# A two-layer transformer kernel: the order of normalisations, transposes and down products in the first and the last pass

**Profile.** How to read it: one execution, slowest core, us unless ns; L and a number is a source line. 1 busy time by engine, 2 the same in 40 slices (tenths; PEclk the granted TensorE clock), 3 DMA queues, 4 the chain that set the end, 5 groups by cost and what they waited for, 6 DMA issues and landing times. The chain is left out here.

```text
span 634.6 us, 15675 instructions; the slowest of 8 cores (628.5 to 634.6 us)
## 1 busy us (share of the span) xinstructions
PE 564.3 (89%) x6338; PEld 351.3 (55%) x6338; DVE 482.5 (76%) x1165; ACT 371.8 (59%) x697; POOL 179.9 (28%) x222
## 2 busy tenths in 40 slices
PE   1989899999999999999998474799899899899885
PEld 1553435555555465555536233657767768767774
DVE  5659899999999999999901997657657667657735
ACT  2663367767777777777793146256656656656640
POOL 3424401333333333320000360062062072062011
PEclk9999999999999999999997695699999999999999
DMA  6547311473334733260002000000000000000000
GB/s 194 177 77 184 102 38 35 112 76 97 71 81 120 77 97 95 57 142 3 2 3 83 2 0 1 1 2 1 1 1 1 2 1 1 2 1 1 2 9 33
DMA packets 25159, 31.45 MB, mean 50 GB/s; under 512 B 7332, under 2 KB 21252, under 8 KB 25088
## 3 DMA queue, kind: packets, MB, share of 16 engines
q1 hardware_dynamic: 18676, 19.18, 11.7%
q0 software_dynamic: 4864, 10.41, 8.6%
q10 hardware_dynamic: 1548, 0.86, 0.5%
HBM read 24.93 MB, written 4.92 MB: 47 GB/s over the span
## 5 line engine op out<-in xcount | busy, mean ns | idle before, releaser
L578 DVE TENSOR_REDUCE max_part<-ps_ring 128x1 f32<-128x512 f32 (+1 forms) x384 | 237.0, 677 | 8.4 <-PE ps_ring L793 5.6
L725 ACT ACTIVATE x_in<-ps_s 128x730 f32<-128x730 f32 x128 | 93.0, 777 | 37.3 <-PE ps_s L836 37.0
L725 ACT ACTIVATE pe_in<-ps_s 128x730 f32<-128x730 f32 x128 | 92.8, 778 | 36.5 <-PE ps_s L836 35.7
L793 PE MATMUL ps_ring<-part 96*32 96x512 bf16 (+1 forms) x768 | 74.8, 380 | 0.4 <-DVE max_part L578 0.4
L793 PE MATMUL ps_ring<-k_stack,q_stack 96*32 96x512 bf16 (+1 forms) x768 | 71.2, 381 | 2.5 <-DVE max_part L578 2.4
L836 PE MATMUL ps_s<-q_stack,k_stack 98*32 98x365 bf16 x1024 | 63.9, 320 | 1.2 <-issue 1.2
L836 PE MATMUL ps_s<-part 98*32 98x365 bf16 x1024 | 63.1, 321 | 1.4 <-issue 0.7
L1687 ACT ACTIVATE lscores<-lscores,s_bias,s_scale 128x256 f32<-128x256 f32 x80 | 46.9, 588 | 10.5 <-DVE s_bias L1886 10.5
L853 PE MATMUL ps_o<-pe_in,v_pad 128*32 128x365 f32 x512 | 51.2, 469 | 0.5 <-ACT pe_in L725 0.5
L853 PE MATMUL ps_o<-x_in,v_pad 128*32 128x365 f32 x512 | 50.9, 469 | 0.0
L1516 PE MATMUL plu<-hn_t,w_sb 128*128 128x128 f32 (+1 forms) x280 | 46.8, 322 | 2.2 <-ACT hn_t L1707 1.3
(11 more groups left out here) (223 smaller groups left out, 1062.3 us busy)
## 6 DMA issues: line engine op xcount, KB each, us to landing
wqkv_sb<-in_L_ffn_wqkv POOLq DMA_DIRECT2D x24, 128.0 KB, 2.6
w_sb<-in_L_ffn_w POOLq DMA_DIRECT2D x16, 170.5 KB, 3.0
k_scratch<-part SPq DMA_DIRECT2D x9, 256.0 KB, 5.0
part<-k_scratch SPq DMA_DIRECT2D x8, 192.0 KB, 4.0
k_stack<-k_scratch SPq DMA_DIRECT2D x7, 192.0 KB, 3.5
w_sb<-in_L_ffn_w POOLq DMA_DIRECT2D x10, 128.0 KB, 2.3
pe_in<-in_const_pe SPq DMA_DIRECT2D x2, 512.0 KB, 10.1
wqkv_sb<-in_x SPq DMA_DIRECT2D x2, 512.0 KB, 10.1
```

Source lines behind the costliest of these rows:

```text
L578: nc.vector.reduce_max(max_part[0:b - a, slot, m:m + 1], use_bank(i)[0:b - a, :], AX_X).then_inc(ring_left, 1)
L725: nc.scalar.activation(probs[step % P_BUFS].rearrange("p (m c) -> p m c", m=2), ps_s[step % S_BUFS][:, :, 0:S_COLS], ACT.Exp, scale=DH1 ** ...
L793: mm = nc.tensor.matmul(use_bank(i)[lo:lo + n_cols, :], q_stack[u][0:PAIR_ROWS, at:at + n_cols], k_stack[u][0:PAIR_ROWS, m * MCOLS:(m + 1) ...
```

**Timings so far.**

| what | us |
|---|---|
| time, median of 3 (634.69 to 636.61) | 634.8 |
| the profiled execution's own time | 636.6 |
| its span on the slowest core, core 6 | 634.6 |
| spans of the 8 cores | 628.5 to 634.6 |
| busy over the span: TensorE / VectorE / ScalarE / GpSimd | 564.3 / 482.5 / 371.8 / 179.9 |
| pass 0: VectorE idle before the second tile's later half of scores (from 390.80) | 1.99 |
| pass 0: VectorE idle before it adds the first heads' output (from 408.09) | 5.95 |
| last pass: TensorE waits for o_t before FIRST_OF_LAST's output product (from 597.24) | 0.68 |
| last pass: TensorE waits for a copy before LAST's third pair of transposes | 0.33 |
| last pass: VectorE idle before it adds LAST's heads' output (from 605.26) | 5.21 |
| granted TensorE clock, 386 to 404 / 404 to 416 / 600 to 614 | 0.50 / 0.87 / 1.00 |

**Reference program.**

```python
x = L0_attn_x                                    # (2, 2048, 256)
x = x + layernorm(attn_ref(layernorm(x), ...))   # 16 heads, full softmax, first stage
x = x + layernorm(ffn_ref(layernorm(x), ...))    # the part below

for l in range(2):                               # inside ffn_ref
    q, k, v = split(shift_token(x) @ wqkv)       # 8 heads of 64
    q, k = rotary(l2norm(q) * qs, l2norm(k) * ks)
    x = x + local_attention(q, k, v) @ wo        # windows of 128, softmax over 256 keys
    h = layernorm(shift_token(x)) * lg + lb
    a, g = split(h @ w1 + b1)                    # 682 columns each
    x = x + (a * gelu(g)) @ w2 + b2
```

**Patch.** It reorders instructions; no instruction is added or taken away. In pass 0, VectorE scales the first tile's probabilities in two halves ahead of and behind the second tile's later scores, copies the transposes, scales the second tile's probabilities, and only then does the third group's norms. In the last pass, TensorE transposes LAST's first two pairs of heads ahead of FIRST_OF_LAST's output product. The final normalisation of the two tiles of the pass before moves from the end of VectorE's program to a place ahead of LAST's `add_heads`. FIRST_OF_LAST's down product goes between LAST's up products (FC is 6), and its addition and final normalisation go between LAST's last gated products. GpSimd's order follows.

```diff
@@ gpsimd
             deviation(FIRST_OF_LAST)
+            add_bias(FIRST_OF_LAST)
+            for t in ended(PASSES):
+                end_deviation(t)
+            add_bias(LAST)
+            deviation(LAST)
             for t in (FIRST_OF_LAST, LAST):
-                add_bias(t)
-            deviation(LAST)
-            for t in (*ended(PASSES), FIRST_OF_LAST, LAST):
                 end_deviation(t)
@@ tensor
             weigh(FIRST_OF_LAST)
+            turn_probs(LAST, [0, 1])
             mix_heads(FIRST_OF_LAST)
-            turn_probs(LAST)
+            turn_probs(LAST, [2, 3])
             shift_mid(FIRST_OF_LAST, PASSES)
...
             for i in range(FC - 1, 2 * FC):
                 up(PASSES, i)
-            for t in (FIRST_OF_LAST, LAST):
-                down(t, PASSES)
+                if i == FC + 2:
+                    down(FIRST_OF_LAST, PASSES)
+            down(LAST, PASSES)
@@ vector
             first_norm(2)
-            for part in range(2):
-                mask_scores(2, part)
-                shift_scores(2, part)
+            mask_scores(2, 0)
+            shift_scores(2, 0)
+            scale_probs(1, [0, 1])
+            mask_scores(2, 1)
+            shift_scores(2, 1)
+            scale_probs(1, [2, 3])
+            copy_probs_t(1)
+            scale_probs(2)
             mix_moments(2, y_of(2))
-            scale_probs(1, [0, 1])
             second_norm(2)
-            scale_probs(1, [2, 3])
             mix_moments(2, x1_of(2))
-            copy_probs_t(1)
             third_norm(2)
-            scale_probs(2)
             for t in pair_tasks(0):
                 add_heads(t)
...
             centre(FIRST_OF_LAST)
+            for step in (end_moments, end_norm):
+                for t in ended(PASSES):
+                    step(t)
             add_heads(LAST)
...
             for i in range(FC, 2 * FC):
                 gated(PASSES, i)
-            for step in (end_moments, end_norm):
-                for t in ended(PASSES):
-                    step(t)
-            for t in (FIRST_OF_LAST, LAST):
-                add_down(t)
-                end_moments(t)
-                end_norm(t)
+                if i == FC + 3:
+                    add_down(FIRST_OF_LAST)
+                    end_moments(FIRST_OF_LAST)
+                if i == FC + 4:
+                    end_norm(FIRST_OF_LAST)
+            add_down(LAST)
+            end_moments(LAST)
+            end_norm(LAST)
```

**Estimate beforehand.** The prediction took VectorE's order to set pass 0's end, with TensorE nearly always busy behind it. Its terms: 634.8 - 5.1 (pass 0) - 1.0 (early transposes) + 1.4 (delayed down product) = 630.1 us, range 628.4 to 631.8.

**Outcome.** The edit saved 1.1% of the run time.

The kernel takes 629.41 us (median of four runs, three of which lie at 627.78 to 630.06) against 635.08 us (the three runs that gave 634.8, and one more). The ratio to before is 0.9894 with a 95% interval of 0.9856 to 0.9932; on the 634.8 us of before that is 628.1 us, 625.7 to 630.5. The profiled execution took 630.06 us, its slowest core, core 2, 628.1. The run left over, in which two cores show a lower TensorE clock (0.93 against 0.97), took 648.65 us and is not in the ratio.

What follows compares the result with a forecast made beforehand.

Steps and rivals of the forecast that it cites:

- the prediction's first step: Pass 0, VectorE: the first tile's copies begin near 395.9 instead of 400.99, 5.1 us earlier, and everything behind moves along.
- The norms fit behind the scaling: Pass 0, VectorE: the moved norms, some 6 us with GpSimd's powers, fit into 5.95 us of idle before the heads' addition.
- The early transposes and the pause: Last pass: early transposes fill waits of 0.68 and 0.33 us, gaining 1.0; two normalisations, 3.2 us, fit a 5.21 us pause.
- The delayed down product: Last pass: FIRST_OF_LAST's down product, 2.75 us, and its normalisation delay LAST's gated products; 1.4 us lost, net 0.4.
- The clock in pass 0: If the granted clock rises only behind pass 0, its later work costs about 6 us more, 636 us; chance of slower 0.03.
- the base of its sum: Whole kernel: the sum starts from the 634.8 us of before and adds only terms for pass 0 and the last pass.

**Why the prediction was right in its mechanism and too small in its sum.**

The main cause of the gain is pass 0. VectorE no longer does the third group's norms before it copies the first tile's transposes, and half of that tile's scaling runs in VectorE's wait for the second tile's scores: the copies start 1.53 us behind those scores instead of 6.70, 5.17 us sooner. That was the prediction's first step (5.1 us). A kernel with the pass 0 part alone has the same 1.53 us, one with everything else has the 6.70.

The forecast was 630.1 us, 4.7 below before, with a range from 628.4; the ratio 0.9894 puts the time at 628.1, 0.3 below the range, and its interval (625.7 to 630.5) holds the forecast. Means of the eight cores in the two profiles, cut at the same events, show where the sum was off:

| stretch | before | after | difference | forecast |
|---|---|---|---|---|
| to the second stage's first addition (not touched) | 342.7 | 340.6 | -2.1 | 0 |
| to the first copy of pass 0 | 54.5 | 49.5 | -5.0 | -5.1 |
| to the next pass's normed tiles | 18.6 | 18.0 | -0.6 | 0 |
| passes 1 to 4 | 175.5 | 175.5 | 0.0 | 0 |
| last stage to LAST's down addition | 33.2 | 33.9 | +0.7 | +0.4 |
| to the end | 6.2 | 6.2 | 0.0 | 0 |
| span | 630.7 | 623.7 | -7.0 | -4.7 |

- The norms fit behind the scaling: right. They end just as the heads' addition begins (406.00 us on the slowest core), which costs nothing that the stretches behind it show.
- The early transposes and the pause: right. The norm of FIRST_OF_LAST comes 8.53 us after its weighing instead of 9.60, 1.07 us sooner (forecast 1.0), and the two earlier tiles' normalisations lie in VectorE's pause without delaying anything.
- The delayed down product: right in kind and nearly in size. From that norm to LAST's down addition took 23.61 us before. At full clock it is now 24.80, a loss of 1.19 us where 1.4 was forecast. The forecast's own steps add up to 1.24, so most of the difference is its rounding; beyond that, the inserted product shifts the next ones by 2.59 us (the distance of two such products before) instead of 2.75, and the last product takes 2.86 instead of 2.75. With the normalisation moved behind the last gated product the stage was 1.27 us shorter, the whole loss, so VectorE's normalisation holds TensorE up there.
- What that step did not have: on three of the eight cores, the slowest among them, the granted clock falls to 0.50 in the 2.27 us wait or just behind it, the product takes 4.3 to 4.5 us instead of 2.86, and the loss is 2.6 to 2.9 us instead of 1.19. With the normalisation moved behind, and a wait of 0.99 us, all eight cores kept the clock. The length of the wait does not decide this alone: in the kernel with the pass 0 part only, the clock fell earlier in the same stage, behind waits of 0.76 and 0.90 us, on eleven of sixteen cores. With product and normalisation left at the end the stage took 30.95 us, 2.4 to 4.1 less than in the kernel after: this part of the change, by itself, costs time.
- The clock in pass 0 was named as the way to a slower time, by rising only behind the pass. It rose inside the first weighing instead (3.21 us on the slowest core, 2.62 on core 6, against 3.58 before on core 6), which goes with the 0.6 us of the third line; on the one core where the weighing took 3.68 us that stretch was 19.1 us long.

The step of the prediction that failed is the base of its sum: it took the 634.8 us of before as fixed and added only the touched stages, so the attention stage stood in it at no change, without a reason. In the means the stages behind it moved by 4.9 us, close to the 4.7 forecast; the attention stage, which the change leaves alone, moved by 2.1. On the slowest cores (core 6 before, with its second stage starting at 345.84 us, and core 2 after, at 343.26) it gives 2.6 of the 6.5 us between the two spans, and the trace shows where. Core 6 before waited 1.30 and 1.18 us for two loads at the very start, and its first matmul began at 12.64 us; core 2 after had neither wait and began at 10.14. First VectorE and TensorE of core 6 before:

```profile
7.23 0.76 DVE L494 BATCH_NORM_STATS2 stats<-x_in 128x6 f32<-128x256 f32 x2 [1.30 <-DMA x_in<-in_x]
...
11.80 0.69 DVE L515 TENSOR_TENSOR hidden<-x_in,pe_in 128x512 f32<-128x512 f32 x1 [1.18 <-DMA pe_in<-in_const_pe]
...
12.64 2.05 PE L752 MATMUL ps_s<-ident,hidden 128*128 128x128 f32 x8 [12.64 <-DVE hidden L515]
```

TensorE of core 2 after:

```profile
10.14 2.05 PE L752 MATMUL ps_s<-ident,hidden 128*128 128x128 f32 x8 [10.14 <-DVE hidden L515]
```

In the means, 1.2 of the 2.1 us are waits of over 0.5 us that TensorE makes between 100 and 330 us, each ahead of a product of attention scores: 1.5 us a core before, on six cores, and 0.3 after, on two. About half of them are put down to the transfer of the row maxima, as the longest of before, on core 7; for the others the profile shows no releaser.

```profile
140.44 0.50 PE L836 MATMUL ps_s<-q_stack,k_stack 98*32 98x365 bf16 x8 [1.66 <-DMA q_stack<-max_rows]
```

A kernel with the last pass's part alone, run on two chips, had 1.1 and 0.1 us of these waits, and its second stage began at 342.3 and 340.1 us. So this swing needs no change of code, and as far as the traces go that part of the gain is luck. What makes the transfers late is not shown, nor whether the swing is as large in the executions without a trace; the slowest core of the three that count after took 628.1, 625.9 and 626.8 us. The swing hid the other miss, the clock's fall at the end, 1.4 us on the slowest core.

The Trainium skill, "TensorE: Matmul & The Clock Gate", section "What's actually happening", says that TensorE's slow clock is the default and that activity releases it. The traces agree: 0.50 (1.2 GHz) from 386 to 404 us before, among long waits, 1.00 (2.4 GHz) through the busy passes 1 to 4, and after the change a fall again at the last wait on three of eight cores.

**What to carry to other kernels.**

Look for work on the engine at the end of a chain that only a later stage needs, and put it behind the work the next engine waits for; both the moved amount (3.7 us of norms here) and the idle hole into which another piece fits (1.5 us of 1.99) are read from the timeline. Before a piece is moved into a dense stretch to "fill" it, follow what then comes later on the same engine: here one normalisation ahead of the last gated product lengthened a wait of the engine that sets the end from 0.99 to 2.27 us. Leaving that product and its normalisation at the end made the last stage 2.4 to 4.1 us shorter than the change has it. And a sum of touched stages is a forecast of the difference; the slowest of eight cores brings a swing of its own, some 2 us here, in waits for loads.

**What the runs showed of the hardware.**

A wait of 2.27 us, behind products at the full clock, goes with a fall of TensorE's granted clock to half on three of eight cores in one execution, so that twelve products took 4.3 to 4.5 us instead of 2.86; with a wait of 0.99 us at this place it fell on none of eight. Elsewhere in the same stage, in the order before the change, it fell behind two waits of 0.76 and 0.90 us on eleven of sixteen cores in two later executions, and on none of the eight of the first profile, with the same waits. What else decides is not shown; with the transposes moved ahead it fell there on none of forty cores.

In several of the experiments the granted clock stood at 0.81 on many cores from 430 to 500 us. The Trainium skill, "TensorE: Matmul & The Clock Gate", section "Seeing it yourself", tells of a current limit that puts a whole die of four cores at 13/16 of the clock while three of its cores run dense matmuls. 13/16 is 0.81, so the figure agrees; the extent does not. In the kernel with the down product left at the end, cores 0 to 5 stood at 0.81 and cores 6 and 7, of the die of cores 4 and 5, at 1.00. The stretch 430 to 500 us, core 5 and then core 6 (columns as in the stretches above, the granted clock before the last two):

```profile
430.00:500.00 70.00, 68.02 (x343) 50.47 (x342) 41.90 (x144) 38.62 (x94) 15.74 (x12) 0.81 0.00 1
430.00:500.00 70.00, 65.45 (x425) 49.88 (x422) 45.18 (x154) 40.65 (x106) 18.77 (x17) 1.00 0.00 1
```
